# Attention with q and k as two fp32r parts instead of three bf16 parts, two heads side by side in TensorE

## The chip, the cores and the metric

One core of one Trainium2 chip runs the kernel. The metric is the device time of one execution in microseconds. The median of three runs of the kernel before is 3195.85 us (3195.23 to 3199.91).

## What is computed

The input is x of shape (8, 1024, 256) in float32. The first half of the layer is causal attention with 16 heads of 16 numbers each, the second half a soft mixture of 64 experts; each is wrapped in layer norms and added to its input.

```python
def _L0_attn_ref(Q, W_packed, b_packed, W_out, b_out):
    qkv = Q @ W_packed + b_packed
    q, k, v = jnp.split(qkv, 3, axis=-1)
    qh, kh, vh = (heads(q), heads(k), heads(v))
    scores = jnp.einsum('bhqd,bhkd->bhqk', qh, kh) / math.sqrt(HD)
    scores = jnp.where(causal, scores, -jnp.inf)
    probs = jax.nn.softmax(scores, axis=-1)
    attn = jnp.einsum('bhqk,bhkd->bhqd', probs, vh)
    return attn.transpose(0, 2, 1, 3).reshape(batch, seq, d) @ W_out + b_out

x = x + _layernorm(_L0_attn_ref(_layernorm(x), ...))
x = x + _layernorm(_L0_ffn_ref(_layernorm(x), phi, W, b))
```

The change touches the attention alone. The expert half (`dispatch_and_experts` and `combine`) stays word for word the same.

## The kernel before

The program is a row of stages, each a block of hand-written instruction lists for the five engines with semaphores between them. Three of them matter here.

**`project_qkv`** makes q, k and v for 16 units of 512 tokens. For each of four 128-row slices of q and k, TensorE multiplies (L380), ScalarE adds the bias (L348) and rounds the result to a first bf16 part (L353). VectorE subtracts that part (L309) and rounds the rest to a second bf16 part (L311), and GpSimd subtracts again for a third (L269). Three bf16 parts together hold the whole float32. They are stored to `parts` in HBM. v goes to `v_ones` with 16 columns of ones beside the 16 columns of each head, so that the product with the probabilities also gives the sum of each row.

**`attend`** works on *quads*: four heads of one batch element, 32 quads in all (8 batches of 4). A head's score needs q times k in full precision, and this is had from six products of parts, `Q_PART = (0, 0, 1, 1, 0, 2)` against `K_PART = (0, 1, 0, 1, 2, 0)`, stacked along the rows of the array: 6 x 16 = 96 rows. Every quad goes through two computations of its scores:

- *Scores by rows* (L700): queries on the partitions, keys along the columns, into `row_ps` (two slots of two PSUM banks). The part above the diagonal is pushed to -3e38 by a matmul of the identity with a mask tile (L703). VectorE takes the maximum over the columns (L637) and so frees the slot. There are 24 groups of row scores in a quad, 18,432 columns in all, and 32 masks of 128 columns. At the end the 32 maxima of each query are split into three bf16 parts (L656 to L664), turned by TensorE (L712), copied (L647) and sent by DMA into three extra rows of the q tile.
- *Transposed scores* (L725): keys on the partitions, queries along the columns, from 96 + 3 = 99 rows, so that the maximum is already subtracted. A quad has twelve *blocks* of key tile and query half, 512, 384, 256 or 128 columns wide (six, two, two and two of them), four heads each: again 18,432 columns. They go to three slots `col_ps`, one bank each. ScalarE takes the exponential of each (L599) and frees the slot. Of the four heads of a block (heads 0 to 3), head 3 needs the slot of head 0 of the same block, since there are three slots.

The product with v (L744) of a block follows three blocks later: four float32 matmuls of 32 output rows each, one for each head.

TensorE's order in the steady state is written out by hand: for each block of `ORDER`, and for each of its four heads, one transposed score, then as many chunks of row scores of the quad two places ahead as the table `PACE` says, and after the four heads the product with v of the block three back. TensorE takes its list strictly in order: if a transposed score waits for its slot, all that is behind it waits too.

```python
for h in range(QUAD):
    scores(q, g, k, h)                       # L725, waits for col_used[slot]
    if two:
        rows_until(q + 2, g2, done, PACE[n * QUAD + h])   # L700, L703, wait for row_used[slot]
pv(q, g, b, kv)                              # L744, waits for exponentials of three blocks ago
```

The last two quads have no row scores beside them (`two` is false), since the row scores run two quads ahead. At the start, the row scores of the first two quads run alone. The rows of ones that belong to the three extra rows stand in the k tiles: VectorE sets them for one tile (L666), ScalarE copies them to the other three (L612). SyncE issues the loads: twelve DMAs of 128 KB for q and k of a quad (L538) and one for v (L540), three quads ahead.

**`close_attention`** divides by the sums, multiplies by `w_out` and normalises. For each unit it loads the numerators (L875) and the inverses of the sums (L876) in two DMAs each.

## Time and profile before

| | us |
|---|---|
| median of three runs | 3195.85 |
| the profiled execution, its own time | 3191.3 |
| span of that execution, first to last instruction | 3189.5 |
| PE busy / DVE busy / ACT busy, whole span | 2930.0 / 2261.5 / 1445.4 |

PE is TensorE, PEld its weight loads, DVE VectorE, ACT ScalarE, POOL GpSimd, SPq the queue of DMAs that SyncE issues. All windows below are in microseconds from the span's start. The stages lie one behind the other: `project_qkv` to about 211, `attend` from there to about 1293 (its steady state from 281 to 1240), `close_attention` from 1293, and the expert half after it. In the timeline a row has the start, the time from the first start to the last end, the engine, the line, the tile written and the tiles read, the shape, the number of instructions that the row merges, and in brackets how long the engine was idle before and who ended it. Matmuls overlap: the time that one costs the stream is the distance from its start to the next start, not its length.

### The profile page before, as it was taken

The page shows a single profiled execution, that of the slowest core. Times are in us where ns is not written, and L with a number is a line of the kernel's source. Part 1 is how long each engine was busy: PE and PEld are TensorE (multiplying, and loading weights), DVE is VectorE, ACT ScalarE, POOL GpSimd, SP SyncE. Part 2 cuts the span into 40 slices and gives each one's busy share as a digit, 9 for nine tenths or more (in the row PEclk, how much of TensorE's full clock was granted, in tenths as well). Part 3 has the DMA queues.
Part 4 walks back from the last instruction along what each step waited for, and adds up shares of the span by engine and source line. Part 5 has one row for each costly group of instructions (what it writes and reads, how often), then busy time and mean ns, then how long its engine had stood idle before and what let it go on. Part 6 is the DMA issues. An engine that isn't in the chain of part 4 may idle for free. (4 is left out here: it accounts for less than half of the span.)

```text
span 3189.5 us, 57742 instructions
## 1 busy us (share of the span) xinstructions
PE 2930.0 (92%) x20896; PEld 2052.0 (64%) x20896; DVE 2261.5 (71%) x3172; ACT 1445.4 (45%) x2420; POOL 765.8 (24%) x833
## 2 busy tenths in 40 slices
PE   8969999999999998599699999999999995999998
PEld 4633333333333333255488888888888885999998
DVE  7977776777767774288678887788887883555554
ACT  4534766767667677000122233232332322565564
POOL 4530212121212122244222222222222220010111
PEclk9977999999999999565799999999999998999999
DMA  6783545454536360466534433344333344555663
GB/s 211 267 220 64 90 78 91 77 91 79 90 68 100 69 101 21 148 193 183 178 75 121 94 92 89 87 98 111 93 88 86 87 120 155 210 201 203 211 212 107
DMA packets 364918, 395.53 MB, mean 124 GB/s; under 512 B 19537, under 2 KB 316882, under 8 KB 354258
## 3 DMA queue, kind: packets, MB, share of 16 engines
q1 hardware_dynamic: 364754, 393.15, 48.5%
q8 instruction: 126, 2.06, 0.3%
q14 instruction: 38, 0.31, 0.0%
HBM read 224.01 MB, written 168.30 MB: 123 GB/s over the span
## 5 line engine op out<-in xcount | busy, mean ns | idle before, releaser
L637 DVE TENSOR_REDUCE att_mx<-att_row_ps 128x1 f32<-128x1024 f32 (+7 forms) x768 | 710.6, 955 | 280.3 <-PE att_row_ps L703 268.2
L599 ACT ACTIVATE att_probs<-att_col_ps 128x512 f32<-128x512 f32 (+3 forms) x1536 | 675.2, 492 | 352.1 <-PE att_col_ps L725 339.9
L1231 PE MATMUL disp_ring<-moe_phi,moe_xfT 128*128 (+1 forms) x4096 | 487.5, 278 | 31.8 <-ACT disp_kept L1194 27.0
L1231 PEld LDWEIGHTS disp_ring<-moe_phi,moe_xfT 128*128 128x128 f32 x4096 | 480.7, 194 | 51.2 <-ACT disp_kept L1194 35.0
L700 PE MATMUL att_row_ps<-att_k,att_q 96*128 96x512 bf16 (+3 forms) x1536 | 459.9, 343 | 54.1 <-DMA att_k<-parts 25.1
L725 PE MATMUL att_col_ps<-att_q,att_k 99*128 99x512 bf16 (+3 forms) x1536 | 455.9, 336 | 40.7 <-ACT att_probs L599 20.5
L1218 POOL TENSOR_TENSOR disp_probs<-disp_probs,disp_inverse 128x1024 f32<-128x1024 f32 x128 | 301.1, 2352 | 797.4 <-DVE disp_inverse L1147 797.4
L1245 PE MATMUL disp_slots_ps<-disp_xf,disp_probs 128*128 128x256 f32 x2048 | 466.6, 381 | 5.9 <-POOL disp_probs L1218 5.9
L1199 ACT ACTIVATE disp_probs<-disp_probs 128x1024 f32<-128x1024 f32 x128 | 135.3, 1057 | 741.9 <-DVE disp_probs L1131 741.9
L1245 PEld LDWEIGHTS disp_slots_ps<-disp_xf,disp_probs 128*128 128x128 f32 x2048 | 381.8, 191 | 54.1 <-POOL disp_probs L1218 6.9
L725 PEld LDWEIGHTS att_col_ps<-att_q,att_k 99*128 99x128 bf16 x1536 | 142.6, 98 | 359.3 <-issue 250.0
L744 PE MATMUL att_o_ps<-att_probs,att_v 128*32 128x512 f32 (+3 forms) x3072 | 332.9, 506 | 0.0
L1586 PE MATMUL comb_o_ps<-comb_y_hi,comb_hi 128*128 128x256 f32 x1024 | 301.1, 294 | 15.6 <-DVE comb_lo L1518 11.1
L1518 DVE TENSOR_TENSOR comb_lo<-comb_turned,comb_hi 128x1024 fp32r<-128x1024 f32 x128 | 156.6, 1224 | 215.3 <-ACT comb_hi L1448 215.3
L1586 PE MATMUL comb_o_ps<-comb_y_lo,comb_hi 128*128 128x256 f32 x1024 | 290.7, 284 | 0.0
L1586 PE MATMUL comb_o_ps<-comb_y_hi,comb_lo 128*128 128x256 f32 x1024 | 290.2, 283 | 0.0
L583 POOL TENSOR_TENSOR att_gate<-att_gate 1x1 f32<-1x1 f32 x256 | 46.9, 183 | 878.5 <-ACT att_probs L599 878.5
L700 PEld LDWEIGHTS att_row_ps<-att_k,att_q 96*128 96x128 bf16 x1536 | 146.7, 99 | 171.2 <-DVE att_mx L637 90.6
L1142 DVE TENSOR_REDUCE disp_total<-disp_probs 128x128 f32<-128x1024 f32 x128 | 248.2, 1939 | 0.3 <-issue 0.3
L1125 DVE TENSOR_REDUCE disp_batch_max<-disp_ring 128x128 f32<-128x1024 f32 x128 | 156.6, 1224 | 103.5 <-PE disp_ring L1231 103.5
L703 PE MATMUL att_row_ps<-att_maskb,all_identb 128*128 128x128 bf16 x1024 | 225.0, 226 | 0.0
L1586 PEld LDWEIGHTS comb_o_ps<-comb_y_hi,comb_hi 128*128 128x128 f32 x1024 | 196.8, 192 | 16.2 <-DVE comb_lo L1518 11.5
(114 smaller groups left out, 3856.1 us busy)
## 6 DMA issues: line engine op xcount, KB each, us to landing
logits<-disp_kept SPq DMA_DIRECT2D x128, 512.0 KB, 5.1
comb_rows<-logits SPq DMA_DIRECT2D x64, 1024.0 KB, 5.2
parts<-qkv_parts SPq DMA_DIRECT2D x64, 384.0 KB, 2.8
att_q<-parts SPq DMA_DIRECT2D x192, 128.0 KB, 5.0
att_k<-parts SPq DMA_DIRECT2D x192, 128.0 KB, 7.6
v_ones<-qkv_v_ones SPq DMA_DIRECT2D x16, 1024.0 KB, 5.5
att_v<-v_ones SPq DMA_DIRECT2D x32, 512.0 KB, 10.3
att_T<-att_o_sb SPq DMA_DIRECT2D x32, 512.0 KB, 3.2
```

Source lines behind the costliest of these rows:

```text
L599: ins = act.activation(probs[i][:, h, 0:width], col_ps[slot][:, 0:width], ACT.Exp, scale=float(HD) ** -0.5)
L637: ins = dve.tensor_reduce(dst, src, AX.X, ALU.max)
L700: ins = pe.matmul(dst, q_rows[g][0:SCORE_ROWS, h, qt * P:(qt + 1) * P], k_rows[g][0:SCORE_ROWS, h, k0:k0 + width], start=True, stop=True)
L703: ins = pe.matmul(row_ps[slot][:, bank, width - P:width], identb[:, :], maskb[:, :], start=False, stop=True, skip_group_check=True)
L725: pe.matmul(col_ps[slot][:, 0:width], k_rows[g][0:SCORE_ROWS + SHIFT_ROWS, h, kt * P:(kt + 1) * P], q_rows[g][0:SCORE_ROWS + SHIFT_ROWS, h ...
L744: ins = pe.matmul(o_ps[h * HPAD:(h + 1) * HPAD, first:HALF], v_ones[g][:, kt, h * HPAD:(h + 1) * HPAD], probs[i][:, h, 0:width], start=(kt ...
L1125: step.done(dve.tensor_reduce(batch_max[:, :], ring[slot][:, :, :].rearrange("p b n -> p n b"), AX.X, ALU.max))
L1142: step.done(dve.tensor_reduce(total[:, :], buf(t).rearrange("p b n -> p n b"), AX.X, ALU.add))
L1218: pool.tensor_tensor(probs[t % NPROB][:, :, :], probs[t % NPROB][:, :, :], inverse[t % 2][:, :].unsqueeze(1).to_broadcast([P, B, P]), ALU. ...
L1231: ins = pe.matmul(ring[slot][:, b, :], xfT[:, e, b * S + t * P:b * S + (t + 1) * P], phi_sb[:, e, bass.ds(c * P, P)], start=(e == 0), stop ...
L1245: ins = pe.matmul(slots_ps[:, b, :], probs[t % NPROB][:, b, :], xf[:, b * MT + t, :], start=(t == 0 and b % 2 == 0), stop=(t == MT - 1), s ...
L1586: ins = pe.matmul(o_ps[t % 2][:, 0:E], p[s][:, c, :], q[k][:, at, :], start=(at == 0 and p is hi and q is y_hi), stop=(at == CHUNKS - 1 an ...
```

## The change

The parts become two fp32r numbers instead of three bf16 numbers, and three products instead of six give the score: 3 x 16 = 48 rows. A head then fits in half of the array's rows. Two heads of a quad, a *pair*, stand in partitions 0 to 63 and 64 to 127 of the same tile, and each matmul names its half by the partitions it starts at. The lines below are those of the changed kernel.

- `project_qkv`: the second rounding and the third part go away; DVE only subtracts (L295), POOL only takes the root. `v_ones` holds v, ones, v (48 columns) for each pair instead of 64.
- `attend`: a group of row scores is now a pair of heads with up to 512 key columns, one bank for each head (L694, 24 groups in a quad as before); the mask is made by four matmuls of 64 rows (L701, `pick` and `maskb`). The two heads of a pair are next to each other in the order of the transposed scores (L723), and row groups come only after a pair. The maxima of the far half of the keys are merged by one more DVE operation (L649). All four k tiles get their ones by eight memsets of DVE (L664); SyncE's first load waits for them.
- `close_attention`: a head's numerators now lie above or below its sums, so the numerators and inverses of a unit are loaded in four DMAs each, of half the partitions (L881, L882), and `w_out` in four.

```diff
-Q_PART = (0, 0, 1, 1, 0, 2)
-K_PART = (0, 1, 0, 1, 2, 0)
+PARTS = 2
+Q_PART = (0, 0, 1)
+K_PART = (0, 1, 0)
+BAND = P // 2
...
-        parts = [[sb(f"parts{k}{c}", [P, 3, HALF], BF16) for c in range(QKT)] for k in range(2)]
-        v_ones = [sb(f"v_ones{k}", [P, NT, HEADS, 2 * HD]) for k in range(2)]
+        parts = [[sb(f"parts{k}{c}", [P, PARTS, HALF], F32R) for c in range(QKT)] for k in range(2)]
+        v_ones = [sb(f"v_ones{k}", [P, NT, HEADS // 2, 3, HD]) for k in range(2)]
...
-                        dve.tensor_tensor(rest[c][:, :], qk[c][:, :], parts[k][c][:, 0, :], ALU.subtract).then_inc(rest_ready, 1)
-                        dve.wait_ge(rest_ready, ONE + QKT * u + c + 1)
-                        dve.tensor_copy(parts[k][c][:, 1, :], rest[c][:, :]).then_inc(part1_ready, 1)
+                        dve.tensor_tensor(parts[k][c][:, 1, :], qk[c][:, :], parts[k][c][:, 0, :].bitcast(F32),
+                                          ALU.subtract).then_inc(part1_ready, 1)
...
+        groups = [(qt, pair, c) for qt in reversed(range(QT)) for pair in range(PAIRS) for c in reversed(range(qt // NEAR + 1))]
...
-                            sp.dma_start(rows[i * HD:(i + 1) * HD, :, :],
-                                         src.rearrange("(h r) n -> r h n", r=HD)).then_inc(loaded[g], 16)
+                            for ab in range(2):
+                                sp.dma_start(rows[ab * BAND + i * HD:ab * BAND + (i + 1) * HD, :, :].bitcast(F32),
+                                             src.rearrange("(h a r) n -> a r h n", a=2, r=HD)[ab]).then_inc(loaded[g], 16)
...
+                sp.wait_ge(ones_ready, ONE + ONES)
                 for g in range(3):
                     load(g, g, 0, used=False)
...
-                dve.memset(ones_rows(0), TWO_ONES).then_inc(ones_ready, 1)
+                for g in range(NQUAD):
+                    for ab in range(2):
+                        dve.memset(k_rows[g][ab * BAND + BAND // 2:(ab + 1) * BAND, :, :].bitcast(F32), 1.0).then_inc(ones_ready, 1)
...
+                    for ab in range(2):
+                        ins = pe.matmul(row_ps[slot][:, ab, 0:width],
+                                        band(q_rows[g], ab, SCORE_ROWS, pair, slice(qt * P, (qt + 1) * P)),
+                                        band(k_rows[g], ab, SCORE_ROWS, pair, slice(c * HALF, c * HALF + width)), start=True, stop=True)
                     if diagonal:
-                        ins = pe.matmul(row_ps[slot][:, bank, width - P:width], identb[:, :], maskb[:, :],
-                                        start=False, stop=True, skip_group_check=True)
+                        for j in range(2):
+                            for ab in range(2):
+                                half = slice(ab * BAND, (ab + 1) * BAND)
+                                ins = pe.matmul(row_ps[slot][:, ab, width - P:width], pick[half, j, :], maskb[half, j, :],
+                                                start=False, stop=True, skip_group_check=True)
...
-                        for h in range(QUAD):
-                            if not ahead:
-                                scores(q, g, k, h)
+                            for h in (2 * pair, 2 * pair + 1):
+                                if not ahead:
+                                    scores(q, g, k, h)
...
                             if two:
-                                rows_until(q + 2, g2, done, PACE[n * QUAD + h])
-                                done = PACE[n * QUAD + h]
+                                rows_until(q + 2, g2, done, PACE[n * PAIRS + pair])
+                                done = PACE[n * PAIRS + pair]
                         pv(q, g, b, kv)
...
-                        sp.dma_start(num[k][:, t, :], rows[t, :, 0:HD, :]).then_inc(in_ready[k], 16)
+                        for a in range(2):
+                            sp.dma_start(num[k][of_parity(a), t, :], rows[t, :, 3 * a, :, :]).then_inc(in_ready[k], 16)
```

TensorE's order in the second block of a quad in the steady loop (512 columns wide). The first score of the block stands just above the first of these rows; the names are those of the tiles (`att_col_ps` transposed scores, `att_row_ps` row scores), REGISTER_ALU computes what the next wait compares. Before:

```order
L700 MATMUL att_row_ps<-att_k,att_q 128x512
L703 MATMUL att_row_ps<-att_maskb,all_identb 128x128
L697 REGISTER_ALU
L700 MATMUL att_row_ps<-att_k,att_q 128x512
L725 MATMUL att_col_ps<-att_q,att_k 128x512
L700 MATMUL att_row_ps<-att_k,att_q 128x512
L703 MATMUL att_row_ps<-att_maskb,all_identb 128x128
L724 REGISTER_ALU
L725 MATMUL att_col_ps<-att_q,att_k 128x512 x2
L700 MATMUL att_row_ps<-att_k,att_q 128x512
L456 REGISTER_ALU
L744 MATMUL att_o_ps<-att_probs,att_v 32x512 x4
```

The same block in the changed kernel, whole:

```order
L723 MATMUL att_col_ps<-att_q,att_k 128x512 x2
L691 REGISTER_ALU
L694 MATMUL att_row_ps<-att_k,att_q 128x512 x2
L701 MATMUL att_row_ps<-att_maskb,att_pick 128x128 x4
L721 REGISTER_ALU
L723 MATMUL att_col_ps<-att_q,att_k 128x512 x2
L694 MATMUL att_row_ps<-att_k,att_q 128x512 x2
L451 REGISTER_ALU
L743 MATMUL att_o_ps<-att_probs,att_v 32x512 x4
```

One group of row scores now stands behind each pair; behind the last score of the block (the second of the second L723 row) come one group and then the product with v.

SyncE's first DMAs of `attend`, with what they wait for, before and changed:

```order
L528 UNCONDITIONAL_BRANCH [waits barrier_Pool_Activation_PE_DVE_SP_release]
L538 DMA att_q<-parts 16x4x1024 x6
L538 DMA att_k<-parts 16x4x1024 x6
L540 DMA att_v<-v_ones 128x8x128
L538 DMA att_q<-parts 16x4x1024 x6
```

```order
L511 UNCONDITIONAL_BRANCH [waits barrier_Pool_Activation_PE_DVE_SP_release]
L522 DMA att_q<-parts 16x2x1024 [waits att_ones_ready]
L522 DMA att_q<-parts 16x2x1024 x5
L522 DMA att_k<-parts 16x2x1024 x6
L524 DMA att_v<-v_ones 128x8x96
```

The first load of q now stands behind the wait for the ones; the number of loads of a quad is the same.

## Rows read from the trace of the kernel before

**Rows 1.** Windows: us, busy (x count) of PE, PEld, DVE, ACT, POOL; PEclk, DMA share, GB/s.

```profile
0.00:200.00 200.00, 184.03 (x640) 112.34 (x640) 179.77 (x427) 101.27 (x161) 102.80 (x91) 1.00 0.73 245
225.00:275.00 50.00, 44.08 (x161) 15.70 (x162) 44.79 (x53) 0.00 (x0) 0.00 (x0) 0.50 0.88 131
281.00:1240.00 959.00, 900.68 (x6751) 360.05 (x6749) 693.43 (x900) 666.75 (x1502) 183.42 (x480) 0.98 0.46 79
1245.00:1289.00 44.00, 35.37 (x262) 9.89 (x261) 0.00 (x0) 32.70 (x84) 12.28 (x32) 1.00 0.05 20
1293.00:1400.00 107.00, 77.13 (x177) 44.36 (x178) 59.37 (x145) 3.27 (x7) 37.72 (x23) 0.55 0.58 182
```

**Rows 2.** Timeline of PE at the two ends of one quad of the steady state.

```profile
600.31 0.38 PE L725 MATMUL att_col_ps<-att_q,att_k 99*128 99x512 bf16 x1
600.53 0.27 PE L700 MATMUL att_row_ps<-att_k,att_q 96*128 96x256 bf16 x1
600.64 0.22 PE L703 MATMUL att_row_ps<-att_maskb,all_identb 128*128 128x128 bf16 x1
600.70 0.38 PE L725 MATMUL att_col_ps<-att_q,att_k 99*128 99x512 bf16 x1
...
602.02 0.43 PE L744 MATMUL att_o_ps<-att_probs,att_v 128*32 128x128 f32 x8
602.38 0.39 PE L725 MATMUL att_col_ps<-att_q,att_k 99*128 99x512 bf16 x1
...
632.75 0.43 PE L744 MATMUL att_o_ps<-att_probs,att_v 128*32 128x128 f32 x8
```

**Rows 3.** Groups by line on PE, 281 to 1240: busy us, mean ns; idle before.

```profile
L744 PE MATMUL att_o_ps<-att_probs,att_v 128*32 128x512 f32 (+3 forms) x2880 | 312.2, 506 | 0.0
```

**Rows 4.** Timeline of PE in the last two quads, without row scores.

```profile
1247.70 1.07 PE L744 MATMUL att_o_ps<-att_probs,att_v 128*32 128x512 f32 x8
...
1265.84 0.43 PE L744 MATMUL att_o_ps<-att_probs,att_v 128*32 128x128 f32 x8
...
1267.97 0.39 PE L725 MATMUL att_col_ps<-att_q,att_k 99*128 99x512 bf16 x1 [0.59 <-ACT att_probs L599]
1268.29 1.06 PE L744 MATMUL att_o_ps<-att_probs,att_v 128*32 128x512 f32 x8
1269.29 0.82 PE L725 MATMUL att_col_ps<-att_q,att_k 99*128 99x512 bf16 x3
1270.43 0.39 PE L725 MATMUL att_col_ps<-att_q,att_k 99*128 99x512 bf16 x1 [0.32 <-ACT att_probs L599]
...
1272.99 1.06 PE L744 MATMUL att_o_ps<-att_probs,att_v 128*32 128x512 f32 x8
```

**Rows 5.** Timeline of ACT beside it: a quad's second half copied out.

```profile
1266.79 0.63 ACT L607 ACTIVATE att_o_sb<-att_o_ps 128x512 f32<-128x512 f32 x1
```

**Rows 6.** Timeline of PE in the combine stage: matmuls with fp32r operands.

```profile
2802.45 0.36 PE L1586 MATMUL comb_o_ps<-comb_y_hi,comb_hi 128*128 128x256 f32 x1
2802.66 0.29 PE L1586 MATMUL comb_o_ps<-comb_y_lo,comb_hi 128*128 128x256 f32 x1
2802.78 0.28 PE L1586 MATMUL comb_o_ps<-comb_y_hi,comb_lo 128*128 128x256 f32 x1
```

**Rows 7.** Timeline of SPq, DVE and PE at the start of attend.

```profile
211.05 2.70 SPq L538 DMA_DIRECT2D att_q<-parts  x6
211.55 1.76 DVE L666 MEMSET att_k<- 32x2048 f32 x1 [8.86 <-PEq L65]
...
225.10 1.01 PE L700 MATMUL att_row_ps<-att_k,att_q 96*128 96x512 bf16 x2 [25.13 <-DMA att_k<-parts]
...
275.09 0.63 PE L725 MATMUL att_col_ps<-att_q,att_k 99*128 99x512 bf16 x1
```

**Rows 8.** Timeline of SPq at the start of close_attention.

```profile
1307.73 0.60 SPq L875 DMA_DIRECT2D close_num<-att_T  x1
```

More of the change, by code:

```diff
@@ L394, in _, with attend @@
                 rounds(pe, body, UNITS, NBUF)
-def attend(nc, parts_in, v_in, identb, mask, out_T):
+def attend(nc, parts_in, v_in, identb, out_T):
     B, _, KT, _ = v_in.shape
@@ L472, in paced_rows @@
             for (_, k), kv in ORDER:
[L473 to L474 removed]
+                for pair in range(PAIRS):
+                    at += block_columns(k)[2] + P
                     marks.append(at)
[L476 to L477 removed]
+            columns = [2 * group_columns(gi) + P for gi in range(NG)]
             out = []
             for m in marks:
[L480 to L482 removed]
+                out.append(sum(1 for n in range(NG) if sum(columns[:n]) <= sum(columns) * m / at))
+            out[-1] = NG
             return out
@@ L517, in quad_loop, with band @@
                 body(B - 1, g, g < NQUAD - 2, g < NQUAD - 3)
[L519 to L523 removed]
+        def band(rows, ab, count, pair, columns):
+            return rows[ab * BAND:ab * BAND + count, pair, columns]
         place.start_sems()
@@ L1614, in block_kernel @@
         identb = place.sb("identb", [P, P], BF16)
-        with Place(nc, "mask") as m:
-            mask = m.sb("mask", [P, P])
-            load_constants(nc, place, ident, identb, mask)
-            project_qkv(nc, x, w_packed, b_packed, ident, parts, v_ones)
-            attend(nc, parts, v_ones, identb, mask, att_T)
+        load_constants(nc, place, ident, identb)
+        project_qkv(nc, x, w_packed, b_packed, ident, parts, v_ones)
+        attend(nc, parts, v_ones, identb, att_T)
         row_max = place.sb("row_max", [P, S // P, B])
```

226 lines of the change are left out of this document (108 added, 118 removed).

## The prediction

> **What bounds the kernel now.** I read the windows by stage first, then TensorE's timeline over one quad, then the last two quads. In the steady state of attend, 281 to 1240, PE is busy 900.68 of 959 us, DVE 693.43 and ACT 666.75 [rows 1]: PE is the tight engine, with some slack on the two others. For the 30 quads that run there this is 23.1 us of DVE and 22.2 us of ACT for each quad. The timeline gives the length of a quad: the same product with v (the 128-column one of the last block) starts at 602.02 and again at 632.75, 30.73 us later [rows 2].
>
> How much of that is PE's own work? A 512-column bf16 matmul holds the stream for 0.22 us (600.31 to 600.53) and a mask for 0.06 (600.64 to 600.70) [rows 2]. A quad has 18,432 row columns, 4,096 mask columns and 18,432 transposed columns; at 0.22 for 512 they make 17.6 us. The products with v take 1.00 us at 512 columns [rows 4] and 0.36 at 128 [rows 2]; with values on that line between, six, two, two and two of them make 9.4. Each starts 0.10 later than the matmul ahead of it would release it (1267.97 to 1268.29 is 0.32, not 0.22 [rows 4]): 1.2. Sum 28.2, so 2.5 us of a quad is waiting.
>
> The last two quads show what is left when the row scores are gone. There the product of the third block starts at 1247.70 and again at 1272.99: 25.29 us for a quad [rows 4], though PE has only 18.5 us of work in it (10.6 and the 7.9 of the transposed scores) and DVE none [rows 1]. The reason is a loop through two engines. The fourth score of a block waits for the exponential of the first one (three slots); behind it stands the product with v; behind that the first score of the next block, whose exponential releases the next fourth score. One turn reads 1267.97 (fourth score), 1268.29 (product), 1269.29 (first score), 1270.43 (next fourth score, after 0.32 us of waiting for ACT): 2.46 us, against 2.1 of exponentials [rows 4].
>
> **The change, part by part.**
>
> *Scores on PE.* If the two halves of the array run at once, a pair costs what one head cost, at the same streaming rate: two fp32r matmuls of 256 columns stand 0.12 us apart (2802.66, 2802.78) [rows 6], close to the 0.11 of a bf16 one (600.53 to 600.64 [rows 2]). The masks double in number and run two at a time, so their time stays. PE's work falls to (18,432 + 18,432 + 8,192) / 2 columns, 9.7 us, plus 10.6 for the products: 20.3. That is below DVE and ACT, and below the loop. That two halves run at once no row shows. The bounds are: not at all, and fully. The nearest row is the product with v, which uses quarters of the array's columns: 2880 matmuls of 506 ns mean make only 312.2 us of busy time, 4.7 at a time [rows 3]. I take fully. The Trainium skill (TensorEngine Tiling, Key Properties) says that row tiles, too, run in parallel; the trace agrees for column tiles, and no run here shows rows.
>
> *The loop.* So the quad is set by the loop: 25.29, plus what the change puts into it. Between a block's last score and its product with v stand, by the order, four row groups of 512 columns without a mask (0.22 each), and in six further blocks one group of 256, 128, 128, 512, 384 and two of 128 columns with two mask steps (0.23, 0.18, 0.18, 0.34, 0.28, 0.36): 2.45 us in a quad. The groups behind the first pair lie inside the 1.14 us from first to fourth score [rows 4] and cost nothing; without that cover they would cost about as much again.
>
> *Weight loads.* After a wait or a change of array shape the load of the weights is not hidden. The first fp32r matmul of a row lasts 0.36 where the others last 0.28 [rows 6]: 0.08. In bf16 it is 0.01 (0.39 [rows 4] against 0.38 [rows 2]). The loop meets this twice in a block (first and fourth score): 24 x 0.08 = 1.9 us. Bounds: 0, if half an array loads early, and 0.19 each if twice that is exposed and more; I take the row of the same operand type.
>
> *What the loop absorbs.* In the block before 1267.97 ACT, not PE, is last: the product ends at 1266.27 (1265.84 + 0.43), the copy of the quad's output starts only at 1266.79 [rows 4, 5]. So 0.5 us is free there; three further blocks have about 0.1 each, an estimate. 0.8 off.
>
> Quad: 25.29 + 2.45 + 1.9 - 0.8 = 28.9. DVE (23.1 and one more small operation) and ACT (22.2) fit in. Gain 1.83 x 30 = **-55**. The clock should stay: in the last quads PE is busy 35.37 of 44 us and still granted 1.00, the level of 2.4 GHz [rows 1].
>
> *The last two quads* get the weight loads without any gain: **+3**.
>
> *Start of attend.* Before, the first load is issued at 211.05 while one memset runs [rows 7]. Now the loads stand behind eight memsets of 1.76 us that begin at 211.55: 14.6 us later. All of PE waits for these loads, as before. The same 1.5 MB then comes in 4 KB instead of 2 KB pieces; landing took 14 us, so between 0 and -6, I take -3. The row scores of the first two quads took 50.0 us (225.10 to 275.09 [rows 7]) at half clock with DVE busy 44.79 [rows 1]; PE no longer limits there, so -5. The three copies by ACT ran under the loads. Together **+6.6**.
>
> *project_qkv.* DVE's second rounding and POOL's subtraction go, but PE is busy 184.03 of 200 us [rows 1] with unchanged work and hides them. The stores of parts grow by a third and those of v shrink by a quarter, at a DMA share of 0.73 [rows 1]. Only the tail after the last matmul shortens: **-1**.
>
> *close_attention.* The first unit waits for four more DMA issues of 0.60 us [rows 8]: **+2.4**. Later units are loaded three ahead.
>
> Sum: -55 + 3 + 6.6 - 1 + 2.4 = -44. The profiled execution took 3191.3 us, so 3147.3. It lies 4.55 below the median of the runs; on the scale of the median **3152**.
>
> **The rivals.**
>
> *A, loads hidden.* The half-array weight loads are taken early, during the other half's stream. The quad is 27.0 and the last quads gain nothing: -112 + 6.6 - 1 + 2.4, so 3092. For it: in the steady state bf16 loads vanish wholly. Against: both scores in question follow a wait.
>
> *B, the halves take turns, slower.* Place: every pair of L694, L701 and L723. PE's work is then 28.2 + 1.9 (twice the masks) + 1.9 (loads), and with the 2.5 of waiting a quad is 34.5: +113, the tail and start +12, about 3325; without exposed loads 3268. It decides when the second matmul of a pair starts later than some 0.13 us after the first instead of at once: at about 40% overlap the gain on a quad is gone. Against it stands [rows 3], for it only that halves by rows appear nowhere.
>
> *C, three engines in step.* With PE no longer ahead, its waits for DVE's slots land in the loop. If 1.6 us of the 2.5 stay on top of 28.9, the quad is 30.5, and the start is not paid back: 3200.
>
> *D, the reading of PSUM is the only bound.* With PE far enough ahead the quad would be DVE's 23.1: -229 + 11, about 2978. Against it: the last quads take 25.29 with DVE idle. The Trainium skill (TensorEngine Tiling, PSUM Bottleneck) says that after tiling the copying out of PSUM may become the limit; by that rule alone this would be the time, and the trace puts the loop above it.
>
> **How the numbers follow.** Forecast 0.55, A 0.20, B 0.12, C 0.10, D 0.03. The forecast's own range is 3110 to 3185 (quads of 27.5 to 30). A measurement can tell some 0.2%, 6.4 us, from no change. The range for 8 in 10 is 3085 to 3210: the forecast, A and C, without B and D. Faster: forecast almost wholly, A, D and a little of C, 0.78; same 0.05; slower 0.17 (B and most of C).
>
> **What would show it.** The last product of a quad should come back after about 28.9 us. L694's two matmuls should start within hundredths of a microsecond; B is right if they are 0.22 apart. The first L723 after a product should last about 0.08 longer than the 0.39 of before, else A. In the loop ACT should be idle for PE before most blocks, and DVE too. The first row score should start near 237. I am wrong if the quad is set elsewhere: if PE's waits for DVE exceed 1 us in a quad (C), or if the granted clock falls below 0.98 in the steady state, which would lengthen everything on PE.

## The result, and the profile after

The change made the kernel slower: 3259.60 us median of 4 runs (3250.26 to 3262.41) against 3195.54 us (3193.92 to 3199.91), a ratio of 1.0193, 95% interval 1.0170 to 1.0216. Forecast were 3152 us, 3085 to 3210. The profiled execution took 3259.76 us, its span is 3257.6 us, 68.1 longer than the span of before, 3189.5.

First the windows of the changed kernel, cut at its own stages; the columns are those of [rows 1], and the lines answer to the five there (project_qkv; the row scores of the first two quads; the thirty quads with row scores; the last two; close_attention):

```profile
0.00:200.00 200.00, 182.07 (x640) 111.82 (x640) 123.50 (x368) 101.34 (x161) 23.02 (x26) 1.00 0.76 277
236.50:287.60 51.10, 37.05 (x225) 19.54 (x227) 44.45 (x54) 0.00 (x0) 0.00 (x0) 0.50 0.84 119
296.50:1263.70 967.20, 902.42 (x7705) 414.48 (x7705) 697.33 (x931) 632.20 (x1500) 184.21 (x480) 0.93 0.46 76
1263.70:1335.00 71.30, 65.18 (x273) 20.99 (x272) 0.00 (x0) 34.72 (x85) 12.27 (x32) 0.50 0.02 9
1373.00:1621.00 248.00, 211.92 (x512) 124.78 (x511) 167.85 (x480) 17.37 (x32) 106.38 (x63) 0.58 0.49 162
```

What catches the eye is the granted clock: 0.93 where [rows 1] has 0.98, and 0.50, the level of 1.2 GHz, where the last two quads of before had 1.00, the level of 2.4 GHz. The busy share of PE in the thirty quads is what it was (902 of 967 us; 901 of 959).

Cut at marks that both traces have, the 68.1 us lie here:

| stretch | before, us | after, us | difference | forecast |
|---|---|---|---|---|
| start to the first product with v | 284.10 | 296.51 | +12.4 | +5.6 |
| thirty quads | 957.82 | 967.19 | +9.4 | -55 |
| the last two quads | 44.85 | 71.28 | +26.4 | +3 |
| last product to the first matmul of close_attention | 32.67 | 37.62 | +5.0 | +2.4 |
| close_attention to the next stage's first matmul | 234.44 | 248.46 | +14.0 | 0 |
| the rest | 1635.62 | 1636.53 | +0.9 | 0 |

The thirty quads need a second cut. The timeline of PE over one of them, at full clock, product with v to product with v (start us, us, engine, line, operation, tiles, shapes, count):

```profile
602.33 1.07 PE L743 MATMUL att_o_ps<-att_probs,att_v 128*32 128x512 f32 x8
...
622.42 1.07 PE L743 MATMUL att_o_ps<-att_probs,att_v 128*32 128x512 f32 x8
623.42 0.50 PE L723 MATMUL att_col_ps<-att_q,att_k 51*128 51x512 f32 x2
623.75 0.39 PE L694 MATMUL att_row_ps<-att_k,att_q 48*128 48x512 f32 x2
623.99 0.29 PE L701 MATMUL att_row_ps<-att_maskb,att_pick 64*128 64x128 bf16 x4
624.08 1.07 PE L723 MATMUL att_col_ps<-att_q,att_k 51*128 51x512 f32 x2
624.66 0.73 PE L694 MATMUL att_row_ps<-att_k,att_q 48*128 48x512 f32 x2
625.32 1.07 PE L743 MATMUL att_o_ps<-att_probs,att_v 128*32 128x512 f32 x8
...
632.40 0.64 PE L743 MATMUL att_o_ps<-att_probs,att_v 128*32 128x512 f32 x4
```

Two scores of 512 columns, one on each half of the array, occupy 0.33 us (623.42 to 623.75), not the 0.22 twice of [rows 2]: the halves do run at once. In all 360 blocks of the thirty quads the two scores of the first pair start within 10 ns of each other. A quad takes 30.07 us (602.33 to 632.40) against 30.73, and ten quads of the thirty are of that length. At that pace thirty would have gained 19.8 us; instead they lost 9.4. The other 29 us go with the clock records: in the thirty quads 134 us are granted half the clock, before 36, those mostly at a batch's turn. The dips of after (the stretches at half clock) lie in the middle of batches too. A quad with 15.8 us of them takes 35.10, which is 0.32 us lost for each us at half clock; at that price the 98 us more make 31, an estimate.

The last two quads run at half clock throughout:

```profile
1263.69 1.93 PE L743 MATMUL att_o_ps<-att_probs,att_v 128*32 128x512 f32 x8
1265.56 1.22 PE L723 MATMUL att_col_ps<-att_q,att_k 51*128 51x512 f32 x3
1267.10 0.79 PE L723 MATMUL att_col_ps<-att_q,att_k 51*128 51x512 f32 x1 [0.32 <-ACT att_probs L599]
1267.82 1.93 PE L743 MATMUL att_o_ps<-att_probs,att_v 128*32 128x512 f32 x8
```

A product lasts 1.87 us (1263.69 to 1265.56) instead of 1.00, a turn of the loop 4.13 (1263.69 to 1267.82) instead of 2.46 [rows 4]. The clock records add something that the means hide: the clock falls at this place in both kernels, just after TensorE has waited for the last split of the maxima (1.30 us before, 1.51 after). Before, it falls at 1241.3 and is back at 1244.7; after, it falls at 1262.7 and is not back until 1334.3, when the last product is almost done. So the difference is not that the clock falls here, but that it stays down.

The closing stage has a new wait. Its waits (engine, line, tile, what it waited for: us in total, times, longest), 1378 to 1615, the third line from the queue of SyncE:

```profile
POOL close_num L915 <- DMA close_inv<-inverse: 71.0, 15, 10.1
PE close_h_ps L992 <- POOL close_num L915: 18.6, 13, 2.9
SPq L901 <- DVE close_xf L968: 27.9, 3, 13.4
```

POOL's division now waits for the last DMA of nearly every unit; in the kernel before that wait was 4.6 us, once. SyncE, which issues all loads and stores of the stage, hardly waits for results any more (27.9 us, three times): of the first 202 us of the stage it spends 180 issuing 148 DMAs, where the kernel before spends 63 of 196 on 91. And the start:

```profile
205.01 1.76 DVE L664 MEMSET att_k<- 32x2048 f32 x1 [7.15 <-PEq L67]
...
220.74 1.76 DVE L664 MEMSET att_k<- 32x2048 f32 x1 [0.48 <-issue]
222.53 2.69 SPq L522 DMA_DIRECT2D att_q<-parts  x6
...
236.53 0.80 PE L694 MATMUL att_row_ps<-att_k,att_q 48*128 48x512 f32 x2 [39.47 <-DMA att_k<-parts]
```

### The profile page after: what moved, and what is told of

It reads as the page before. It is cut to its first block and busy times, and to the rows that moved or that the text cites. A ratio compares the mean times of both kernels' runs of the same rounds, so it can differ in the third digit from the quotient of the medians.

```text
span 3257.6 us, 59867 instructions
## 1 busy us (share of the span) xinstructions
PE 2957.8 (91%) x21920; PEld 2127.4 (65%) x21920; DVE 2208.4 (68%) x3147; ACT 1408.5 (43%) x2417; POOL 688.1 (21%) x778
## 5 line engine op out<-in xcount | busy, mean ns | idle before, releaser
L599 ACT ACTIVATE att_probs<-att_col_ps 128x512 f32<-128x512 f32 (+3 forms) x1536 | 642.6, 493 | 442.3 <-PE att_col_ps L723 435.9
L631 DVE TENSOR_REDUCE att_mx<-att_row_ps 128x2 f32<-128x1024 f32 (+3 forms) x512 | 415.5, 823 | 250.7 <-PE att_row_ps L701 221.3
L723 PE MATMUL att_col_ps<-att_q,att_k 51*128 51x512 f32 (+3 forms) x1536 | 492.4, 462 | 65.6 <-ACT att_probs L599 38.2
L723 PEld LDWEIGHTS att_col_ps<-att_q,att_k 51*128 51x128 f32 x1536 | 225.8, 200 | 442.7 <-issue 292.2
L694 PE MATMUL att_row_ps<-att_k,att_q 48*128 48x512 f32 (+3 forms) x1536 | 362.3, 408 | 57.6 <-DMA att_k<-parts 39.5
L743 PE MATMUL att_o_ps<-att_probs,att_v 128*32 128x512 f32 (+3 forms) x3072 | 365.8, 552 | 0.0
L631 DVE TENSOR_REDUCE att_mx_far<-att_row_ps 128x2 f32<-128x1024 f32 x256 | 312.4, 1220 | 36.3 <-PE att_row_ps L694 35.7
L694 PEld LDWEIGHTS att_row_ps<-att_k,att_q 48*128 48x128 f32 x1536 | 179.9, 202 | 82.3 <-issue 39.8
```

The lines of the kernel that those rows point to most:

```text
L599: ins = act.activation(probs[i][:, h, 0:width], col_ps[slot][:, 0:width], ACT.Exp, scale=float(HD) ** -0.5)
L631: ins = dve.tensor_reduce(dst, row_ps[slot][:, :, 0:group_columns(gi)], AX.X, ALU.max)
L694: ins = pe.matmul(row_ps[slot][:, ab, 0:width], band(q_rows[g], ab, SCORE_ROWS, pair, slice(qt * P, (qt + 1) * P)), band(k_rows[g], ab, SC ...
L723: pe.matmul(col_ps[slot][:, 0:width], band(k_rows[g], ab, SCORE_ROWS + SHIFT_ROWS, pair, slice(kt * P, (kt + 1) * P)), band(q_rows[g], ab, ...
L743: ins = pe.matmul(o_ps[h * HPAD:(h + 1) * HPAD, first:HALF], v_ones[g][:, kt, (h // 2 * 3 + h % 2) * HD:(h // 2 * 3 + h % 2 + 2) * HD], pr ...
```

## The experiments

All of them change the changed kernel, except one that is made on the kernel before (the last row of the table). The question of the clock comes first, since most of the loss lies there; then the loop, the closing stage and the start, and last what the parts make together. One table holds what was read in each profiled execution: a quad at full clock (median of those of the thirty without a dip), the thirty quads, how much of them was at half clock, the last two quads, the closing stage, and the median of all runs.

| kernel | quad | thirty quads | at half | last two | closing | median (range), us |
|---|---|---|---|---|---|---|
| before | 30.73 | 957.8 | 36 | 44.9 | 234.4 | 3195.54 (3193.92-3199.91) |
| after | 30.07 | 967.2 | 134 | 71.3 | 248.5 | 3259.60 (3250.26-3262.41) |
| scores repeated in all quads | 30.67 | 953.8 | 42 | 48.5 | 248.0 | 3243.73 (3221.07-3249.82) |
| repeated in the last two | 30.07 | 967.1 | 134 | 48.5 | 248.2 | 3238.47 (3220.86-3254.68) |
| groups behind the first pair | 29.73 | 974.0 | 206 | 71.8 | 249.3 | 3264.05 (3252.52-3267.57) |
| product between the pairs | 30.73 | 978.5 | 105 | 71.0 | 248.0 | 3281.17 (3271.17-3304.91) |
| groups between third and fourth | 29.06 | 909.7 | 60 | 71.4 | 248.0 | 3198.63 (3196.61-3204.38) |
| v as before | 30.07 | 952.6 | 96 | 71.8 | 234.1 | 3236.34 (3230.47-3254.27) |
| loads wait for their memsets | 30.07 | 977.9 | 162 | 71.3 | 248.3 | 3256.86 (3244.09-3260.21) |
| product between, v, loads | 30.72 | 1008.6 | 193 | 72.3 | 234.8 | 3264.65 (3242.66-3271.83) |
| the same, repeated in the last two | 30.72 | 964.6 | 64 | 85.2 | 234.2 | 3258.22 (3238.29-3275.44) |
| repeated in all, v, loads | 30.65 | 951.9 | 41 | 48.8 | 238.8 | 3193.87 (3189.46-3196.53) |
| third and fourth, v, loads, last two | 29.07 | 907.2 | 54 | 48.5 | 234.7 | 3146.04 (3145.40-3157.20) |
| before, last two thinned | 30.73 | 957.8 | 37 | 55.7 | 238.6 | 3200.25 (3198.53-3206.81) |

### Is it the clock? Scores computed twice

The edit repeats a matmul into the same bank, so that TensorE streams more and nothing else changes:

```diff
-                def scores(q, g, k, h):
+                def scores(q, g, k, h, again=False):
...
+                    if again:
+                        pe.matmul(col_ps[slot][:, 0:width], ..., start=True, stop=True)
                     pe.matmul(col_ps[slot][:, 0:width], ..., start=True, stop=True).then_inc(col_ready[slot], 1)
...
-                                    scores(q, g, k, h)
+                                    scores(q, g, k, h, h in (1, 2))
```

> Every second and third score of a block is computed twice, the same matmul into the same bank: 9,216 columns a quad more on TensorE, nothing else. Theory C (the granted clock fell because TensorE streams less): the half-clock stretches between 320 and 1240 us that are not at a batch's turn vanish, and so does the one in the last two quads (they fall from 71.3 us to 48 to 52); the repeats cost up to 1 us a quad at full clock; 3215 to 3255. Rival W (the clock is no cause, or follows something else, such as how many rows of the array are used): the half-clock stretches stay, the repeats come on top, 3275 to 3310.

```profile
297.70:1251.50 953.80, 916.25 (x8424) 495.21 (x8423) 695.10 (x931) 633.57 (x1500) 183.41 (x480) 0.98 0.45 77
1251.50:1300.00 48.50, 43.74 (x313) 18.11 (x312) 0.00 (x0) 33.84 (x85) 12.22 (x32) 0.97 0.03 13
```

More work, less time: the granted clock is 0.98 again in the thirty quads and 0.97 in the last two, a quad at full clock is 0.6 us longer, and the thirty are 13.4 us shorter than in the changed kernel, the last two 22.8. The half-clock stretches that are left in the thirty lie at the batches' turns, some 6.8 us at each. The profiled execution took 3223.85 us at a mean clock of 0.931; four of the others have 0.919 to 0.921 and 3242 to 3250, so the dips are not banned from every execution. By the medians the gain is 16 us: all six executions lie below all four of the changed kernel, by 0.4 us at the nearest, and the intervals of the two ratios to the kernel before still touch (1.0152 to 1.0186, and 1.0170 to 1.0216).

The same in the last two quads only, `scores(q, g, k, h, not two and h in (1, 2))`:

> The same repeats, but only in the last two quads, which have no row scores. With them TensorE streams there about what it streamed in the kernel before (18.5 us a quad). Theory C: the granted clock stays 1.00 there until the last product, the two quads take 47 to 52 us instead of 71.3, 3236 to 3242. Rival W: the two quads take 70 to 80 us, 3258 to 3270.

```profile
1263.00:1311.50 48.50, 43.77 (x313) 18.13 (x312) 0.00 (x0) 33.94 (x86) 12.21 (x32) 0.96 0.03 13
```

48.5 us instead of 71.3 at a clock of 0.96, as theory C had it; the clock falls at the start of these quads here too and is back after 3.4 us. The thirty quads stay as they were (967.1). The median is 21 us lower.

### The other direction, on the kernel before

```diff
-                    pe.matmul(col_ps[slot][:, 0:width], k_rows[g]..., q_rows[g][..., h, q0:q0 + width], start=True, stop=True
+                    cut = width // share
+                    pe.matmul(col_ps[slot][:, 0:cut], k_rows[g]..., q_rows[g][..., h, q0:q0 + cut], start=True, stop=True
...
-                                scores(q, g, k, h)
+                                scores(q, g, k, h, 1 if two else 4)
```

> The other direction, on the kernel before: in the last two quads a transposed score computes only the first quarter of its columns, so that TensorE streams about 12.5 us a quad there instead of 18.5, as little as the changed kernel does or less. Three quarters of these scores are left out; the exponentials read the old values in the bank. Theory C (less streaming lowers the granted clock): part or all of the last two quads, which ran at 1.00 and took 44.9 us, runs at 0.50 and they take 48 to 70 us, 3195 to 3215 in all. Rival W (the clock follows something else that only the changed kernel has, such as half-array matmuls or fp32r): 1.00 to the last product, 39 to 43 us, 3187 to 3192.

```profile
1242.00:1297.70 55.70, 45.34 (x273) 11.61 (x272) 0.00 (x0) 33.92 (x86) 12.27 (x32) 0.51 0.03 13
```

A quarter of the score columns, and the last two quads take 55.7 us instead of 44.9, at 0.51 instead of 1.00: 3200.25 us (3198.53 to 3206.81, 7 runs), a ratio of 1.0029 (1.0018 to 1.0041). Nothing of the change is in this kernel, neither half-array matmuls nor fp32r in attend, so a clock that stays down needs neither. With the repeats, which add matmuls alone and bring it back, this says that how much TensorE has to stream bears on it. Two things are not shown. The edit takes away some 6 us of streaming a quad, three times what the change takes away there. And less streaming means longer pauses in the same loop; no run parts the two. The Trainium skill (TensorE: Matmul & The Clock Gate, Part 1) says that the array's clock is gated by how busy the engine has been; the trace agrees, with 1.00 and 0.51 for the same instructions, some of them made shorter.

### What sets a quad: three places for the row groups

Theory L held that the groups behind the fourth score, on the loop through ACT, were priced too low. First all groups behind the first pair:

```diff
             out[-1] = NG
+            for n in range(0, len(out), PAIRS):
+                out[n] = out[n + 1]
             return out
```

> Row groups that stood between a block's fourth score and its product with v now stand behind the first pair. Theory L (the loop, with the groups behind the fourth score priced too low): at full clock a block's stretch from fourth score to product falls back to 0.25 to 0.40 us (7.56 us a quad in the changed kernel, 3.2 in the last two quads of the one before), the stretch from first to fourth score grows by less than that; a quad of 27.0 to 28.2 instead of 30.07, 3180 to 3205 in all. Rival R (the groups cost what they cost anywhere, or DVE's two slots make TensorE wait when two groups come together): the stretch from first to fourth score grows by what the other loses, quad 29.5 to 30.5, 3245 to 3275.

A miss for theory L: quad and time lie where rival R had them. The stretch from fourth score to product did fall (0.40 to 0.43 us at 512 columns instead of 0.65 to 0.79), but the one quad without a dip takes 29.73 us, because three or four groups in a row now wait for DVE's two slots. Timeline of PE in the block with four of them:

```profile
615.42 0.43 PE L703 MATMUL att_row_ps<-att_maskb,att_pick 64*128 64x128 bf16 x4
616.34 0.33 PE L696 MATMUL att_row_ps<-att_k,att_q 48*128 48x128 f32 x2 [0.48 <-DVE att_mx L633]
```

And the clock was down more often, 206 us of the thirty quads. 16 of the 26 dips begin 28.3 to 29.5 us into a quad, just behind the block of four groups; that its waits bring the clock down is likely, but not shown by itself.

Then the product with v ahead of the second pair, to run it while the first score's exponential runs:

```diff
+                            if pair == 0:
+                                pv(q, g, b, kv)
-                        pv(q, g, b, kv)
```

> The product with v of a block moves from behind the second pair of scores to between the two pairs. Theory L2 (the quad is set by the loop of first score, its exponential, fourth score, product, next first score): the product now runs while the exponential of the first score runs, the wait of the fourth score for ACT vanishes, and a quad at full clock is set by TensorE's own order, DVE (23.1 us) or ACT (22.2 us): 24 to 26.5 us instead of 30.07; the streaming is the same in a shorter time, so the half-clock stretches get no longer; 3060 to 3140 in all. Rival R2 (DVE's two slots, or the fp32r weight loads and halves waiting for each other, set the quad, not the loop): 28 to 30 us, 3190 to 3250.

A clear miss for theory L2, and slower than R2 had it too: 30.73 us a quad, and 3281.17 us in all. The timeline shows why:

```profile
618.41 0.50 PE L723 MATMUL att_col_ps<-att_q,att_k 51*128 51x512 f32 x2
618.75 0.40 PE L694 MATMUL att_row_ps<-att_k,att_q 48*128 48x512 f32 x2
618.98 0.40 PE L723 MATMUL att_col_ps<-att_q,att_k 51*128 51x512 f32 x1
619.60 0.49 PE L723 MATMUL att_col_ps<-att_q,att_k 51*128 51x512 f32 x1 [0.21 <-ACT att_probs L599]
619.68 0.64 PE L694 MATMUL att_row_ps<-att_k,att_q 48*128 48x512 f32 x2
...
620.38 1.06 PE L743 MATMUL att_o_ps<-att_probs,att_v 128*32 128x512 f32 x8
```

The wait has not gone, it has moved: now the second score of a block waits for the exponential of the third one of the block ahead (618.41 to 619.60), and behind it stand again a group and the product. Each score needs the bank of the score three back, so in both orders that were run some score waits for an exponential, and what stands between that score and the product adds to the block.

So the third try leaves the product where it is and puts the groups of the second pair into the wait itself, ahead of the fourth score:

```diff
                             for h in (2 * pair, 2 * pair + 1):
+                                if two and h == QUAD - 1:
+                                    rows_until(q + 2, g2, done, PACE[n * PAIRS + pair])
+                                    done = PACE[n * PAIRS + pair]
...
-                            if two:
+                            if two and pair == 0:
                                 rows_until(q + 2, g2, done, PACE[n * PAIRS + pair])
```

> Row groups that stood between the fourth score and the product stand between the third and the fourth score, where TensorE waits some 0.2 to 0.3 us for ACT in most blocks. Theory L3 (the wait of every fourth score for the first one's exponential, three slots, sets the block, and what stands behind the fourth score adds to it): the stretch from fourth score to product falls from 7.56 to 3.5 to 5 us a quad, that from first to fourth grows by less than half of it; 28.0 to 29.4 us at full clock instead of 30.07, 3205 to 3242 in all if the granted clock behaves as in the changed kernel. Rival P (TensorE itself is busy in order, and a group costs the same wherever it stands): 29.8 to 30.5, 3250 to 3270.

```profile
603.59 0.50 PE L723 MATMUL att_col_ps<-att_q,att_k 51*128 51x512 f32 x2
603.93 0.40 PE L694 MATMUL att_row_ps<-att_k,att_q 48*128 48x512 f32 x2
604.17 0.29 PE L701 MATMUL att_row_ps<-att_maskb,att_pick 64*128 64x128 bf16 x4
604.27 0.47 PE L723 MATMUL att_col_ps<-att_q,att_k 51*128 51x512 f32 x1
604.27 0.70 PE L694 MATMUL att_row_ps<-att_k,att_q 48*128 48x512 f32 x2
604.97 0.50 PE L723 MATMUL att_col_ps<-att_q,att_k 51*128 51x512 f32 x1
605.40 1.06 PE L743 MATMUL att_o_ps<-att_probs,att_v 128*32 128x512 f32 x8
```

First to fourth score 1.38 us here (603.59 to 604.97), fourth to product 0.43; in the changed kernel 1.27 and 0.65 for this block. Over a quad the second sum falls from 7.56 to 4.14 us and the first grows from 13.10 to 15.53, by more than the half that was expected, because in two blocks three and four groups meet and wait for DVE: these two grow by 1.77 us, the other ten by 0.63, for 1.22 and 2.21 less behind the fourth score. Net 29.06 us, inside the forecast of L3. The time fell by 61 us, to 3198.63, below the 3205 to 3242 that L3 had with the clock unchanged. The thirty quads of the profiled execution fell by 57.5, and 30 x 1.01 are only 30 of them. The other 27 go with the clock:

```profile
297.10:1206.75 909.65, 857.86 (x7704) 398.33 (x7703) 690.20 (x931) 636.01 (x1500) 183.37 (x480) 0.97 0.48 81
1206.75:1278.20 71.45, 65.37 (x273) 21.01 (x272) 0.00 (x0) 34.72 (x85) 12.23 (x32) 0.50 0.02 9
```

0.97 in the thirty quads, with 60 us at half clock instead of 134; what is left of dips lies at the batches' turns and in the first quad. The last two quads, which the edit does not touch, are still at 0.50.

### The closing stage and the start

The packing of v undone: the buffers, the slice in the product and all of close_attention as in the kernel before:

```diff
-        v_ones = [sb(f"v_ones{k}", [P, NT, HEADS // 2, 3, HD]) for k in range(2)]
+        v_ones = [sb(f"v_ones{k}", [P, NT, HEADS, 2 * HD]) for k in range(2)]
-    VW = QUAD // 2 * 3 * HD
+    VW = QUAD * HPAD
-                                        v_ones[g][:, kt, (h // 2 * 3 + h % 2) * HD:(h // 2 * 3 + h % 2 + 2) * HD],
+                                        v_ones[g][:, kt, h * HPAD:(h + 1) * HPAD],
```

> The packing of v (one block of ones between two heads) is undone: v with its ones and the stage that closes attention stand as in the kernel before, everything else as changed. Theory D (the eight finer loads of a unit land late and POOL waits for them, 71 us in the stage against 5): the stage from its first matmul to the next stage's first falls from 248.5 to 233 to 237 us, and it starts 2 to 5 us sooner after the last product; attend unchanged; 3238 to 3248. Rival I (the stage is longer because TensorE enters it with a lower clock): it stays at 245 to 250, 3255 to 3265.

```profile
SPq L894 <- DVE close_xf L961: 140.2, 16, 16.3
POOL close_num L908 <- DMA close_inv<-inverse: 4.7, 1, 4.7
```

Theory D: the wait for the DMA is back at 4.7 us, once; SyncE waits for results again before the stores of every unit (16 times); the stage takes 234.1 us, though TensorE still enters it from the last two quads at half clock, and it starts 33.6 us after the last product instead of 37.6. These are 18 us. The median fell by 23, a little more than the 3238 to 3248 expected. The profiled execution fell by 29, of which 15 lie in its thirty quads (96 us of dips instead of 134); that is no effect of the edit that any run shows, since dips come and go from one execution to the next.

```diff
-                sp.wait_ge(ones_ready, ONE + ONES)
                 for g in range(3):
+                    sp.wait_ge(filled, ONE + 2 * (g + 1))
                     load(g, g, 0, used=False)
...
-                        dve.memset(..., 1.0).then_inc(ones_ready, 1)
+                        dve.memset(..., 1.0).then_inc(filled, 1)
```

> The first loads of quad 0 wait for the two memsets of their own buffer only, those of quad 1 for the next two, and so on, instead of all for eight. Theory S (the start is late by the memsets ahead of the loads): the first load is issued at 208 to 210 instead of 222.5, the first row score runs at 222 to 227 instead of 236.5, and the time falls by 9 to 14 us: 3246 to 3251. Rival: the time of landing sets it, since the same bytes are read behind the stores of the stage before: first row score at 232 to 236, 3255 to 3262.

```profile
209.39 2.69 SPq L522 DMA_DIRECT2D att_q<-parts  x6
...
223.17 0.79 PE L695 MATMUL att_row_ps<-att_k,att_q 48*128 48x512 f32 x2 [25.82 <-DMA att_k<-parts]
```

The mechanism is as expected: first load at 209.39, first row score at 223.17, first product at 283.18 instead of 296.51. The median shows only 3 us of the 13, a miss for the time that theory S gave: 162 us of dips in the thirty quads ate the rest in the profiled execution.

### Together

Four kernels put the edits above together, each edit as its diff shows it. The first two are on the product between the pairs; the second of them has the repeats where `not two and h in (1, 2)`:

> The product between the pairs, v and the closing stage as in the kernel before, and loads that wait for their own memsets only. If the three act on different places, their gains add: the product's (120 to 200 us), 14 to 18 for the closing stage, 9 to 14 for the start; 3035 to 3115, faster than both kernels. If the product's move gives nothing (R2), 3215 to 3240.

> The same with the second and third score of each block computed twice in the last two quads. Theory C: if these two quads still run at half clock with the product moved, the repeats bring it back to 1.00 there and save another 10 to 25 us; if they run at full clock anyway, the repeats change the two quads by -1 to +4 us.

3264.65 us (3242.66 to 3271.83) and 3258.22 us (3238.29 to 3275.44), the first slower than both of its forecasts. Start and closing stage gave what they should (first product at 283.4 and 284.1, stage 234.8 and 234.2), the order took it back. Three whole quads of the first ran at half clock, 47.18 us each: the very first, and two just after a batch's turn. The second is a miss for theory C as it was put: with the repeats the last two quads were still at half clock, and took longer than without:

```profile
1248.70:1333.80 85.10, 79.24 (x316) 31.34 (x315) 0.00 (x0) 36.67 (x87) 12.27 (x32) 0.50 0.02 9
```

So repeats do not always bring the clock back once it has fallen; in this order they did not, with PE busy for 79.24 of 85.10 us. In the first of the two, the same quad takes 30.72 us at full clock or 47.18 wholly at half: the same instructions run at either level, and how much they stream does not settle it alone.

The other two repeat by a count, the matmul of the repeat standing under `for _ in range(again)`: `(1 if two else 2) * (h in (1, 2))` on the order of the changed kernel, and `2 * (not two and h in (1, 2))` on the order with the groups between third and fourth.

> The order of the changed kernel with the second and third scores computed twice in every quad and three times in the last two, v and the closing stage as before, loads that wait for their own memsets only. Theory C: granted clock 1.00 from 300 to the last product but for the batches' turns, 30.66 us a quad, the last two 50 to 56 us, the closing stage 233 to 237: 3185 to 3205, no slower than the kernel before by more than 0.4%, and executions closer together than the 29 us between the fastest and the slowest of the first repeat run. Rival: the executions still differ by over 20 us.

3193.87 us (3189.46 to 3196.53, 10 runs), ratio 0.9998 (0.9989 to 1.0008). With the clock held, the start and the closing stage repaired, the changed scores are as fast as those of before, and the executions lie within 7.1 us of each other. The closing stage takes 238.8 us, above the 233 to 237 expected; the run on the kernel before with thinned scores has 238.6, and no run shows why.

> That order, with v and the closing stage as in the kernel before, loads that wait for their own memsets only, and the second and third scores of the last two quads computed three times. If the parts act on different places the gains add: 20 to 55 (order), 14 to 18 (closing stage), 10 to 13 (start), 18 to 22 (last two quads at 1.00): 3155 to 3200. If the granted clock falls more often in the steady state because TensorE's order has become shorter, 3200 to 3230.

```profile
283.50:1190.80 907.30, 855.70 (x7712) 398.56 (x7713) 690.26 (x931) 635.65 (x1500) 183.38 (x480) 0.97 0.50 85
1190.80:1239.30 48.50, 46.90 (x353) 21.70 (x352) 0.00 (x0) 34.02 (x85) 12.23 (x32) 0.97 0.03 13
1271.60:1506.40 234.80, 206.83 (x513) 122.25 (x513) 178.59 (x480) 17.36 (x32) 106.34 (x63) 0.59 0.56 169
```

3146.04 us (3145.40 to 3157.20), ratio 0.9859 (0.9840 to 0.9879): faster than both kernels, and below the 3155 to 3200 expected, since the order gave 60 us with what it saves of half clock, not 20 to 55. That it comes near the 3152 forecast for the change itself is chance: it is another order with another sum. The gains add, place by place, against the profiled execution of the changed kernel: 60 us in the thirty quads, 22.8 in the last two, 13.0 at the start, 19.0 in the closing stage and ahead of it.

## Why the prediction was wrong

By its own steps, in the order of what they cost.

**"The clock should stay": the step that failed, some 50 us.** It rested on [rows 1], where the last two quads of before are busy 35.37 of 44 us and granted 1.00, and took from it that a less busy TensorE keeps its clock. But in the last two quads the changed kernel asks for less than those quads did. There the scores were 7.9 us of streaming a quad; two of four now run at once, about 5.9 (an estimate, three quarters), beside the same 10.6 of products. The thirty quads, too, were to hold less work for their length than that example: 20.3 us in 28.9 by the prediction's own sum, against its 18.5 in 25.29. Repeated scores brought the clock back in both places (0.98 and 0.97), and removing 6 us a quad from the kernel before in its last two quads cost it the clock there. The price: 29 us in the thirty quads, and 23 in the last two, which should have lost 3 and did lose 3.6 where repeats kept the clock up. The text named the consequence as what would make it wrong, but gave the case no rival and no chance; none of the rivals has it.

**The quad, 30.07 us for 28.9: the mechanism right, a size off, 35 us.** The loop was the bound, and the sum went by its two stretches. From fourth score to product, [rows 4] have 3.20 us a quad; 2.45 for the groups and 0.96 for half of the weight loads were to be added, which makes 6.61; measured 7.56. Half of the difference is one block in which two groups stand behind the fourth score and the second waits for DVE's slots (1.28 us where 0.76 were reckoned), the rest some 0.04 a block. From first to fourth score 12.69 should have become 12.85 and became 13.10. The weight load itself was right: a block of 128 columns without a group takes 0.25 us from fourth score to product instead of 0.16, and 0.08 was the term. The own range of the forecast, 27.5 to 30, just misses 30.07.

**"Later units are loaded three ahead", 16.6 us.** The closing stage was priced at one first unit, +2.4, at 0.60 us for an issue. That left SyncE's own time out. Eight loads in place of four, at about 1 us each, and stores that now take 2.5 us each to issue fill its queue (180 of 202 us), so the loads land too late for nearly every unit, not for the first alone. Undoing the packing of v gave the 14 us of the stage and 4 ahead of it back.

**The start, +12.4 for +5.6.** Most of this, 6.1 us, is the row scores of the first two quads, which took 51.1 us, not 45: DVE is busy 44.45 us of them, as before, and PE's shorter work gave nothing. The first row score came at 236.53, "near 237", but that was luck: three terms were off and made up for each other. project_qkv ended 6.5 us sooner, not 1 (the memsets begin at 205.01, [rows 7] have 211.55). The eight memsets took 17.5 us, not 14.1, since 0.48 lies between two of them. Landing took 14.0 us as before, not 3 less (222.53 to 236.53). That the loads wait for the memsets was right; with that wait loosened the first row score came at 223.17.

**What held.** The halves run at once: the two of a first pair start within 10 ns and the next start follows after 0.33 us, not 0.44, so B falls. The loads are exposed (0.25 us for 0.16), so A falls. PE waits for DVE in one block of a quad, about 0.5 us and not over 1, so C, although it had the length of the quad nearly right, had it for another reason. D falls as the text said: the loop sets the quad, and DVE is busy 697 of 967 us. The Trainium skill (TensorEngine Tiling, PSUM Bottleneck) says that after a fourfold speedup by tiling the copying out of PSUM may become the limit; the speedup here is at most twofold, and the trace has another limit.

**What stays open.** The changed kernel and the one with the groups between third and fourth score stream the same columns in a quad, in 30.07 and 29.06 us, and the first has dips in mid-batch while the second has almost none. Less waiting is the likely reason, but no run varied the pauses alone. Streaming per time does not order the kernels either: with the same columns, the quad of 29.73 us goes with 206 us at half clock and that of 30.73 with 105. Nor is it settled why the dips of one kernel come and go between executions.

## What to carry to other kernels

When a change takes streaming away from TensorE and the loop through another engine stays, ask first whether the granted clock will hold, stage by stage, against the stage of the old trace that streams least; PE's busy share does not answer it (0.80 of the last two quads before at a clock of 1.00, 0.91 after at 0.50). Take the work off the loop in the same step: what stands between the last score and the product added its length here, while in the wait ahead of that score most of it was free as long as no more than two groups met. And a layout that is changed for one stage is paid for by the stage that reads it, at every unit, in the queue that issues its loads.

## What the runs showed of the hardware

Less work was slower by itself: with a quarter of the score columns two quads took 10.9 us longer, and 9,216 columns more in each quad made the whole kernel some 16 us faster by the medians. PE's busy share told nothing of it: 0.93 of the thirty quads with the clock at 0.93 (902 of 967 us), 0.94 with it at 0.98. Issuing is no fixed price either: beside eight loads a unit, the second store of a unit takes 1.36 to 4.54 us to issue (SP's queue, after), and 0.51 in the last three units, after 1590 us, when the last load is long issued (1574); the kernel with four loads has 0.45 to 0.51 throughout. One unit of each:

```profile
1456.26 1.62 SPq L901 DMA_DIRECT2D x<-close_x  x1
1457.98 3.90 SPq L902 DMA_DIRECT2D xf<-close_xf  x1
```

The same two stores with v as before:

```profile
1446.81 0.40 SPq L894 DMA_DIRECT2D x<-close_x  x1
1447.30 0.46 SPq L895 DMA_DIRECT2D xf<-close_xf  x1
```
